# Two bias additions move from accumulating DMAs to GpSimd tensor additions

### Which function is being tuned?

```python
def _L0_attn_ref(x, Wq, Wk, Wv, Wo, bo):     # 16 heads, rotary q and k, causal
    ...
    return out @ Wo.T + bo
def _L0_xattn_ref(kv, q, Wq, bq, Wk, bk, Wv, bv, Wo, bo):
    ...
    return out @ Wo.T + bo
def _L0_ffn_ref(hidden_states, Wq, keys, down_embed, up_embed, Wg, Wu, Wd):
    ...
    down = down_embed[indices]
    up = up_embed[indices]
    w = jnp.einsum('btd,bthkd->bthk', hidden_states, down)
    w = jax.nn.silu(w) * jax.nn.softmax(scores, axis=-1)
    experts_states = jnp.einsum('bthk,bthkd->btd', w, up)
    mlp = jax.nn.silu(hidden_states @ Wg.T) * (hidden_states @ Wu.T) @ Wd.T
    return mlp + experts_states
x = _layernorm(x + _L0_attn_ref(x, ...), axis=-1)
x = _layernorm(x + _L0_xattn_ref(ctx_1024, x, ...), axis=-1)
x = _layernorm(x + _L0_ffn_ref(x, ...), axis=-1)
```

### What does the change do?

Each accumulating DMA over all four tiles is replaced by four POOL tensor additions of 128x512, one for each tile, in place in `xres`. DVE's residual sum now waits for its own tile's addition, and the second group of additions waits for each tile's transposition instead of for the last one. The place of the additions in POOL's program is unchanged.

```diff
@@ def residual_sum(b, n):
-                dve.wait_ge(xb_ready if n < TT else xb2_ready, at(b, 16, 16))
+                dve.wait_ge(xb_ready if n < TT else xb2_ready, at(b, TT, t + 1))
...
-            def add_bias(bias, done):
-
-                pool.sem_inc(pool_gate, 1)
-                pool.dma_start(xres[:, :, :], bias[:, :].unsqueeze(1).to_broadcast([P, TT, D]),
-                               accum_op=ALU.add).then_inc(done, 16)
-
...
             def batch(b, first):
                 pool.wait_ge(x_in, at(b, 16, 16))
-                add_bias(bo_all, xb_ready)
+                for t in range(TT):
+                    g.tensor_tensor(xres[:, t, :], xres[:, t, :], bo_all[:, :], ALU.add).then_inc(xb_ready, 1)
                 for i in range(ROTATIONS):
...
-                pool.wait_ge(xt_done, at(b, 8, TT))
-                add_bias(bo2_all, xb2_ready)
+                for t in range(TT):
+                    pool.wait_ge(xt_done, at(b, 8, t + 1))
+                    g.tensor_tensor(xres[:, t, :], xres[:, t, :], bo2_all[:, :], ALU.add).then_inc(xb2_ready, 1)
```

### Where does the old version spend its time?

The page is one execution under the profiler, slowest core; times in us unless marked ns, Lnnn a source line. Parts: engine busy times, 40 slices in busy tenths (PEclk is TensorE's granted clock), DMA queues, the critical chain, the costliest instruction groups (busy, mean ns, idle before and its releaser), DMA issues.

```text
span 3417.9 us, 51897 instructions
## 1 busy us (share of the span) xinstructions
PE 3212.5 (94%) x16032; PEld 1882.3 (55%) x16032; DVE 2719.8 (80%) x7335; ACT 1075.4 (31%) x3401; POOL 1287.1 (38%) x1141
## 2 busy tenths in 40 slices
PE   8999989999899998999999999999989999899995
PEld 4674456744566445754467544674456744566432
DVE  2449788798788978789777997879888798887975
ACT  2550035401453015520165102641035500354011
POOL 3005542155322553226531365214643056421554
PEclk9999999999999999999999999999999999999998
DMA  4025734267333663337632485235843268342654
GB/s 142 26 63 184 252 111 131 71 199 237 110 110 112 190 222 88 107 118 221 212 89 90 149 263 160 76 102 171 266 142 100 77 192 263 112 136 73 195 160 119
DMA packets 212776, 498.99 MB, mean 146 GB/s; under 512 B 88208, under 2 KB 89616, under 8 KB 210416
## 3 DMA queue, kind: packets, MB, share of 16 engines
q0 software_dynamic: 158464, 297.99, 30.5%
q1 hardware_dynamic: 54000, 197.29, 16.5%
HBM read 734.14 MB, written 8.39 MB: 217 GB/s over the span
## 4 chain that ended last, share of the span: by engine, by line
PE 59%; DVE 25%; issue 7%; ACT 5%; POOL 2%; DMA 1%; SPq 0%; DVEq 0%; POOLq 0%; ACTq 0%
PE S L613 9%; PE M L373 8%; PE T L602 8%; PE M L602 5%; PE O L602 5%; PE O L457 4%; PE S L427 4%; PE T L442 4%; PE S L509 3%; DVE y L1063 3%; ACT vp L754 3%; DVE top1i L971 3%; DVE rowsG L1016 2%; PE T L366 2%; DVE top L969 2%
## 5 line engine op out<-in xcount | busy, mean ns | idle before, releaser
L1206 POOL DMA_INDIRECT rowsG<-table_dram,idx x1024 | 1148.6, 1122 | 1385.4 <-DVE y L1063 754.7
L1016 DVE CUSTOM_DVE_ANT_0 rowsG<-rowsG,x 128x512 f32<-128x512 f32 x1024 | 686.4, 711 | 85.7 <-DMA rowsG<-table_dram,idx 49.7
L1063 DVE SCALAR_TENSOR_TENSOR y<-rowsG,gvalid,y 128x512 f32<-128x512 f32 x944 | 718.1, 761 | 24.1
L613 PE MATMUL S<-ring,qT 128*128 128x512 f32 x1024 | 461.8, 594 | 10.2 <-DVE qT L1102 10.0
L713 ACT ACTIVATE pT<-T 128x512 f32<-128x512 f32 (+4 forms) x704 | 307.6, 489 | 519.1 <-PE T L442 244.3
L602 PE MATMUL T<-actT,ring 128*128 128x512 f32 x1024 | 450.7, 593 | 0.0
L613 PEld LDWEIGHTS S<-ring,qT 128*128 128x128 f32 x1024 | 193.2, 190 | 260.7 <-issue 236.9
L602 PEld LDWEIGHTS T<-actT,ring 128*128 128x128 f32 x1024 | 193.9, 190 | 242.0 <-issue 241.1
L744 ACT ACTIVATE vp<-S,nmax 128x512 f32<-128x512 f32 (+3 forms) x512 | 265.9, 531 | 97.3 <-DVE nmax L896 95.8
L896 DVE TENSOR_REDUCE nmax<-S 128x2 f32<-128x256 f32 (+3 forms) x256 | 209.8, 822 | 106.3 <-PE S L430 101.5
L427 PE MATMUL S<-kT,qT 32*128 32x384 f32 (+3 forms) x1024 | 211.2, 490 | 48.8 <-DVE kT L891 48.8
(11 more groups left out here) (153 smaller groups left out, 4245.1 us busy)
## 6 DMA issues: line engine op xcount, KB each, us to landing
ring<-pieces_dram SPq DMA_DIRECT2D x336, 512.0 KB, 5.6
xres<-bo_all POOLq DMA_DIRECT2D x16, 1024.0 KB, 10.3
rowsG<-table_dram,idx POOLq DMA_INDIRECT x1024, 4.8
xT<-x_feat_dram SPq DMA_DIRECT2D x8, 1024.0 KB, 8.7
xres<-x_tok_dram SPq DMA_DIRECT2D x8, 1024.0 KB, 11.4
out_dram<-y POOLq DMA_DIRECT2D x32, 256.0 KB, 3.3
ctxT<-ctx_feat_dram SPq DMA_DIRECT2D x8, 240.0 KB, 12.1
bo_all<-rows_dram SPq DMA_DIRECT2D x2, 256.0 KB, 5.7
```

The lines of the kernel that those rows point to most:

```text
L613: last = mm(accs[t], lhsT=hid[k % 2][:, t * P:(t + 1) * P], rhs=w, start=(k == 0), stop=(k == CHUNKS - 1))
L1016: return v.tensor_tensor_reduce(out=rowsG[:, g % SLOTS, 0:D], in0=rowsG[:, g % SLOTS, 0:D], in1=x2[:, t, :], scale=1.0, scalar=0.0, op0=AL ...
L1063: ins = v.scalar_tensor_tensor(out=y3[:, t, :], in0=rowsG[:, g % SLOTS, D:EROW], scalar=gvalid[:, t, e:e + 1], in1=base, op0=ALU.mult, op1 ...
L1206: g.indirect_dma_start(out=rowsG[:, n % SLOTS, :], out_offset=None, in_=table, in_offset=bass.IndirectOffsetOnAxis(ap=idx[:, t, e:e + 1], ...
```

### What were the times without the change?

| quantity | value |
|---|---|
| median of 3 runs (lowest to highest) | 3420.05 us (3419.6 to 3425.6) |
| profiled execution: time, span | 3419.6 us, 3417.9 us |
| PE, DVE, POOL, ACT busy | 3212.5 (94%), 2719.8 (80%), 1287.1 (38%), 1075.4 us (31%) |
| bias DMA `xres<-bo_all` x16: POOL time of one, issue to landing | 1433 ns, 10.3 us (median) |
| POOL multiplication L1234, 128x512 x32: mean of one | 1371 ns into qT, 1274 ns into kT |
| DVE dot L1016 x1024: mean of one, idle before them | 711 ns, 85.7 us |
| chain that ended last | PE 59%, DVE 25%, issue 7%, ACT 5%, POOL 2%, DMA 1% |

### Did it help?

The kernel now needs 1.5% more time.

The kernel became slower: 3469.3 us median (3466.9 to 3489.7) against 3420.2 us, a ratio of 1.0148 with a 95% interval of 1.0125 to 1.0172. That is +49 us, where +14 us was forecast and 3448 us was the upper end of the range.

A forecast was written before the change was run, and what follows sets the result against it. PE's wait on the chain from cross-attention's first maximum was taken as the bound: 20 us there plus 3 us at the heads, less some 9 us of relief, gives +14 us, 3434 us, range 3414 to 3448.

The forecast's parts named there:

- 20 us before cross-attention: Start of cross-attention: first maximum about 2.8 us late, PE losing up to that in each of seven batches, 20 us.
- 9 us of relief: Whole kernel: some 9 us back from later portions absorbing delay and fewer DMA bytes beside gathers and weight loads.
- The old bias DMAs were hidden: Residual sums: they wait only for PE's output projection, so the DMAs' 10.3 us are hidden; quickening them brings nothing directly.
- The way to a faster kernel that I named: Gather queue: 16 MB less traffic cuts DVE's 50 us row waits by a third or more; near 3408 us; faster 0.15.
- A POOL addition holds a DVE dot back: DVE beside POOL: each addition holds DVE off SBUF about 1.0 us, four 4 us, against 1.19 us slack before the maximum.
- What follows the late maximum: Cross-attention: the chain through ACT's exponentials to PE's transpose already makes PE wait 1.54 us; PE loses up to 2.8 us more.
- The head of a batch: Batch head: two additions fall into DVE's dots, cosine products some 3 us later, PE has projections queued; 0 to 1 us, 3 us in all.

### Why was the prediction wrong?

The direction, the place and the first mechanism were right; the size was not. +14 us was forecast, +49 us was measured, outside the range. The forecast was 20 us before cross-attention and 3 us at the heads, less 9 us of relief. The traces have 25.4 us before the first maximum of cross-attention (the maximum of the scores that ACT's exponentials and then PE's transposes wait for), 14.0 us behind it, 9.8 us at the heads and in batch 0, 0.9 us in the MLP, and no relief.

**The old bias DMAs were hidden: right.** No DVE work waited for them before, and taking them away gave nothing back that the traces show. The way to a faster kernel that I named was 16 MB fewer DMA bytes beside the gathers and so shorter waits for the gathered rows; these waits rose a little instead (49.7 to 54.3 us).

**A POOL addition holds a DVE dot back: right, and a little larger than I took it.** I took 1.0 us for each addition from one overlap in the trace before, a DVE dot product of 1.75 us beside a POOL multiplication. A run of three additions (3.71 us) held one dot for all of their time, 4.63 us instead of 0.68, and the fourth stretched a tiny operation from 0.17 to 1.11 us: 4.9 us together instead of 4. Less the 1.2 us that DVE had idled before the first maximum this is 3.7 us; the first maximum of cross-attention came 3.6 us late in each of seven batches, 25.4 us, where I had 2.8 us and 20 us. The trace before already had a longer case that I did not read: a DVE addition with both inputs in SBUF took 2.96 us beside a run of POOL multiplications, once in each of the seven batches.

```profile
857.42 3.72 POOL L1234 TENSOR_TENSOR kT<-pT,cos 128x512 f32<-128x512 f32 x3
858.74 2.96 DVE L891 TENSOR_TENSOR kT<-kT,rinvs 128x512 f32<-128x512 f32 x1 [2.27 <-POOL kT L1234]
```

A control shows that it is the holding: with four extra small gathers in the place of the additions, which keep POOL as busy, the kernel took 3420.4 us against 3419.3 us.

The Trainium skill, "SBUF — State Buffer", section "Who interferes with whom", says that DVE and GpSimd share one pair of SBUF ports as an exclusive lock, and that a DVE instruction with both inputs in SBUF contends with a GpSimd instruction that reads SBUF. With that the traces agree: dots, which have two SBUF inputs, took up to 8.58 us beside POOL's tensor operations, while in the trace before the DVE multiplication with one input in PSUM kept its 0.69 us in all 13 places where it ran beside a POOL multiplication, as here:

```profile
845.81 1.28 POOL L1234 TENSOR_TENSOR qT<-pT,cos 128x512 f32<-128x512 f32 x1
845.83 0.69 DVE L887 TENSOR_TENSOR rinvs<-O,sin 128x512 f32<-128x512 f32 x1
```

**What follows the late maximum: this is the step that failed.** I let the delay pass into PE's wait, priced nothing behind it, and even set 9 us against it for later portions that would absorb part of it and for fewer DMA bytes; no row stood behind these 9 us. Nothing was absorbed. PE lost the 3.6 us in two places: its wait for the exponentials grew from 1.54 to 3.95 us, and the rest went just ahead of that, for the most part in a new wait of 0.94 us for ACT, which had itself waited for the held DVE work. Behind the longer wait the granted clock was 0.53 of full speed over 7.3 us, which is the 1.2 GHz level for most of that time: sixteen score matmuls took 2.06 us instead of 1.15. That cost a further 2.0 us a batch, 14 us in all, and I had no term for it. A run tested the clock alone. With only the cross-attention bias as additions the kernel took 3471.3 us; the same kernel with PE kept at work through the wait, by matmuls whose result nobody reads, took 3446.3 us, with the dot held just as long and the maximum just as late. The Trainium skill, "TensorE: Matmul & The Clock Gate", section "What's actually happening", says that PE's clock is gated to 1.2 GHz or let through at 2.4 GHz by how busy PE has been; the rows of the changed kernel agree in the two levels and in the order of wait and slow stretch.

**The head of a batch: too small.** I counted 0 to 1 us a batch, 3 us in all. It was 0.3 to 1.6 us a batch, 7.3 us, plus 2.5 us in batch 0, which I had left out. In the batch that was read, held dots pushed DVE's additions of the MLP result and its rotary work back by about 2 us, and the projections queued on PE covered only part: in front of the rotation matmuls PE waited 0.45 us and 0.72 us, where it had not waited before. With only the self-attention bias as additions the kernel took 3439.0 us: 13.9 us at the heads of batches 1 to 7 and 7.3 us in cross-attention, where a slow stretch of PE appeared in three of seven batches.

The main cause, with its numbers: two-input additions on POOL hold DVE off SBUF just before the first maximum of cross-attention (25.4 us of the 49), and the wait of 3.95 us that this leaves on PE is followed by a stretch at its lower clock (14 us). Heads and batch 0 make the other 10 us. With only the cross-attention bias as additions the kernel already takes 3471.3 us.

**What stays open.** The stretch at the lower clock costs 2.0 us a batch in the changed kernel and 4.2 us where only the cross-attention bias is changed, with the same 3.95 us of wait in front. With only the self-attention bias as additions it also appeared in three batches behind a wait of only 1.54 us. The costs go roughly with how long PE ran at the lower clock: about 7 us a batch in the changed kernel (2.0 us lost), 10 to 14 us with the cross-attention bias alone (3.7 to 5.1 us lost), 10 us in the three batches with the short wait (2.6 us lost). What sets that length, and when the stretch comes behind a short wait, was not settled. It is also open why the heads lose 13.9 us with the self-attention bias alone and 7.3 us in the changed kernel, though the dots there are held for about as long (23 to 24 us more than before in either); so the two halves could not be made to add up.

### What carries over to other kernels?

POOL's busy share says nothing on what a POOL tensor operation costs: look at which DVE work runs beside it, and count its full time as DVE time where that work reads two SBUF operands. An accumulating DMA whose result nobody waits for cost nothing that showed here; an engine operation put in its place has to be fitted into a part of the timeline where DVE is idle or reads PSUM. When a delay lands in front of a PE wait, price the matmuls behind it at the slow clock as well; here that added 14 us to a delay of 25.4 us. And look for the longest overlap of the two engines that the trace has, not for one: the 2.96 us beside a run of POOL work stood in the trace before.

### What was not expected of the hardware?

DVE often did not get in between POOL instructions that follow each other closely: in each of the seven batches one dot was held through three additions before cross-attention. At the head of batch 1 one dot was held through four additions and two cosine multiplications, 7.42 us of POOL work; its recorded start even lies ahead of the first addition (timelines of POOL and DVE after):

```profile
416.25 4.94 POOL L1222 TENSOR_TENSOR xres<-xres,bo_all 128x512 f32<-128x512 f32 x4
421.16 2.48 POOL L1229 TENSOR_TENSOR qT<-pT,cos 128x512 f32<-128x512 f32 x2
415.61 8.58 DVE L1016 CUSTOM_DVE_ANT_0 rowsG<-rowsG,x 128x512 f32<-128x512 f32 x1
```

In the next batch the same six POOL instructions and the dots took turns instead: four additions took 5.90 us, not 4.94, and four dots 1.75 us each. Then POOL loses time too, but both cases delay DVE. What decides between them was not tested.
